# The second layer's image tokens made once for all four batches, 16 columns at a time

**Profile.** How to read it: one execution, slowest core, us unless ns; L and a number is a source line. 1 busy time by engine, 2 the same in 40 slices (tenths; PEclk the granted TensorE clock), 3 DMA queues, 4 the chain that set the end, 5 groups by cost and what they waited for, 6 DMA issues and landing times.

```text
span 1676.4 us, 25931 instructions
## 1 busy us (share of the span) xinstructions
PE 1580.9 (94%) x7968; PEld 1190.7 (71%) x7968; DVE 1280.6 (76%) x3552; ACT 1096.5 (65%) x2323; POOL 560.3 (33%) x1313
## 2 busy tenths in 40 slices
PE   6899999999999999999999999999999999999993
PEld 3565489999456459999756537999965654899981
DVE  3698279898789538899779835999887982798985
ACT  1697278886388537888438926888726872788860
POOL 0243034443044214444214403444403430344430
PEclk9899999999999999999999999999999999999995
DMA  9010310010311221001121122000030113000100
GB/s 316 22 44 16 113 56 25 20 36 1 114 34 39 78 69 54 20 20 31 51 73 40 45 90 75 20 21 24 22 113 23 41 31 113 15 25 20 36 1 16
DMA packets 65953, 83.90 MB, mean 50 GB/s; under 512 B 29188, under 2 KB 36628, under 8 KB 65816
## 3 DMA queue, kind: packets, MB, share of 16 engines
q1 hardware_dynamic: 63144, 77.11, 15.6%
q10 hardware_dynamic: 2672, 5.13, 0.9%
HBM read 41.49 MB, written 34.10 MB: 45 GB/s over the span
## 4 chain that ended last, share of the span: by engine, by line
PE 75%; DVE 10%; ACT 8%; issue 3%; DMA 1%; SPq 1%; POOL 1%; POOLq 0%; ACTq 0%; DVEq 0%
PE ps_w L1006 41%; PE ps_s L1006 16%; PE ps_t L1006 11%; PE ps_b L1006 5%; ACT probs L577 3%; DVE probsT_low L758 3%; DVE row_max L822 2%; PE ps_b L1140 2%; ACT probsT_high L558 2%; ACT probsT L566 2%; DVE probs L846 1%; DVE stat L831 1%; ACT probs L592 1%; PE ps_m L1006 1%; DMA slots<-out_all 1%
## 5 line engine op out<-in xcount | busy, mean ns | idle before, releaser
L558 ACT ACTIVATE probsT_high<-ps_t 128x512 fp32r<-128x512 f32 x640 | 384.3, 600 | 101.6 <-PE ps_t L1006 101.5
L758 DVE TENSOR_TENSOR probsT_low<-probsT,probsT_high 128x512 fp32r<-128x512 f32 x560 | 385.0, 688 | 39.4 <-ACT probsT L566 34.6
L566 ACT ACTIVATE probsT<-ps_t 128x512 f32<-128x512 f32 x640 | 387.2, 605 | 0.0
L1006 PE MATMUL ps_w<-gram,probsT_high 128*128 128x416 f32 (+2 forms) x1280 | 383.1, 310 | 0.0
L1006 PE MATMUL ps_w<-gram_low,probsT_high 128*128 128x384 f32 (+2 forms) x1280 | 352.1, 304 | 0.0
L485 POOL TENSOR_SCALAR exp_bias<-row_max 128x1 f32<-128x1 f32 x320 | 136.8, 428 | 544.7 <-DVE row_max L822 544.7
L592 ACT ACTIVATE probs<-ps_s,exp_bias 128x508 f32<-128x508 f32 x320 | 220.9, 691 | 130.6 <-POOL exp_bias L485 89.6
L1006 PE MATMUL ps_s<-slots 96*128 96x512 f32 x640 | 281.1, 481 | 21.2 <-DVE row_max L773 9.7
L1006 PE MATMUL ps_t<-slots 98*128 98x512 f32 x640 | 252.2, 415 | 1.8 <-ACT probsT L566 1.4
L1006 PEld LDWEIGHTS ps_w<-gram_low,probsT_high 128*128 128x128 f32 (+1 forms) x1280 | 242.0, 189 | 6.5
L1006 PE MATMUL ps_w<-gram,probsT_low 128*128 128x400 f32 (+2 forms) x1280 | 246.1, 314 | 0.0
(11 more groups left out here) (168 smaller groups left out, 2100.9 us busy)
## 6 DMA issues: line engine op xcount, KB each, us to landing
slots<-parts SPq DMA_DIRECT2D x128, 192.0 KB, 3.3
parts<-probsT_high SPq DMA_DIRECT2D x16, 512.0 KB, 4.0
parts<-probsT_high SPq DMA_DIRECT2D x24, 256.0 KB, 3.7
parts<-probsT_low SPq DMA_DIRECT2D x8, 512.0 KB, 3.4
parts<-x_sb SPq DMA_DIRECT2D x8, 512.0 KB, 3.9
slots<-probsT_high SPq DMA_DIRECT2D x24, 128.0 KB, 3.3
parts<-probsT_low SPq DMA_DIRECT2D x12, 256.0 KB, 3.6
ctx_sb<-in_ctxT ACTq DMA_DIRECT2D x3, 1024.0 KB, 5.5
```

The costliest lines, as they stand in the source:

```text
L558: nc.scalar.activation(probsT_high[1 - par][:, t, :], ps_t[:, t % 2, :], ACT.Exp, scale=SCALE)
L566: nc.scalar.activation(probsT[:, t, :], ps_t[:, t % 2, :], ACT.Exp, scale=SCALE).then_inc(pt_block[l], 1)
L758: nc.vector.tensor_tensor(probsT_low[1 - par][:, t, :], probsT[:, t, :], probsT_high[1 - par][:, t, :].bitcast(F32), ALU.subtract).then_in ...
L1006: return nc.tensor.matmul(out, lhsT, rhs, start=start, stop=stop)
```

**Starting point.**

| what | value |
|---|---|
| median of three runs | 1678.19 us (1675.7 to 1682.73) |
| profiled execution, its own time / its span | 1678.24 us / 1676.4 us |
| PE busy | 1580.9 us (94%) |
| DVE busy | 1280.6 us (76%) |
| ACT busy | 1096.5 us (65%) |
| POOL busy | 560.3 us (33%) |
| chain that ended last, PE's share | 75% |
| mean granted TensorE clock | 0.983 |

**Reference program.**

```python
text_ehs = ehs[:, :-4]                   # ehs: (4, 512, 512)
ip_ehs = ehs[:, -4:]
q, k_t, v_t = heads(x @ W_q), heads(text_ehs @ W_k), heads(text_ehs @ W_v)
probs_t = softmax(q @ k_t.T * scale)
text_out = probs_t @ v_t
k_ip, v_ip = heads(ip_ehs @ W_k_ip), heads(ip_ehs @ W_v_ip)
qsem = l2norm(probs_t @ text_ehs)
sem = qsem @ l2norm(ip_ehs).T
probs_ip = softmax(q @ k_ip.T * scale + 0.5 * sem) * spatial_mask
ip_out = probs_ip @ v_ip
out = (text_out + ip_out) @ W_out + b_out + x
```

**Modification.** A new input holds the 16 image tokens of all batches side by side, `[E, 16]`; SyncE loads it with the weights. In batch 0, after layer 0's heads, TensorE makes the keys, squared norms and values of all 16 tokens in one bank; ScalarE copies them out. In each batch `keys` copies that batch's four key columns into the bank of each channel block by one product with the identity. `ip_context` is gone from the filling step, with its two VectorE copies; TensorE's wait ahead of the first head is now for the last Gram block and the last value block. The values are stored to DRAM once, by SyncE, late in layer 1 of batch 0.

```diff
+            sp.dma_start(ctx_ip[:, :, :], ctx_ipT.rearrange("(k p) t -> p k t", p=P)).then_inc(ctx_ip_in, 16)
             load_small("o1", wo1, weights_in)
...
+            def store_ip_values():
+                sp.wait_ge(ip_in, 1)
+                sp.sem_inc(passed, 1)
+                sp.dma_start(vip_dram, vip[:, :]).then_inc(vip_stored, 16)
...
                 split_and_loaded(b, b, 1, ("k1", "q1"))
+                if b == 0:
+                    store_ip_values()
                 repeat_ip_values(b)
...
+            def image_tokens():                      # ScalarE
+                act.wait_ge(ip_done, 1)
+                for m in range(CBN):
+                    nc.scalar.activation(k_ip[0:CB[m], m, :], ps_m[0:CB[m], IPS * m:IPS * m + IPS], ACT.Copy)
+                nc.scalar.activation(ip_norm2[:, :], ps_m[:, IPS * CBN:IPS * CBN + IPS], ACT.Copy)
+                nc.scalar.activation(vip[:, :], ps_m[0:IPS, P:P + C], ACT.Copy).then_inc(ip_in, 1)
...
                 def context_done():
-                    wait_freed(act, b, "vip", 0)
-                    act.dma_start(vip_dram, vip[:, :]).then_inc(vip_stored, 16)
                     if ahead:
                         act.wait_ge(stored["q1"], STORES * (b + 1))
                         load_ctx(act, b + 1)
...
-                if second:
-                    ip_context(b)                    # VectorE
...
                     by_keys(b, "v1", "v1", 3)
-                    ip_context(b)                    # TensorE
...
-            def ip_context(b):
-                pe.wait_ge(ip_sq_in, b + 1)
-                over_e(free_bank(b, "ipn", 0)[:, 0:IPN], lambda e: ones[:, :].to_broadcast([P, P]), lambda e: ip_sq[:, e, :]).then_inc(job_done, 1)
-                over_e(free_bank(b, "vip", 0)[0:IPN, 0:C], lambda e: ctx_sb[:, e, TEXT1:T], lambda e: w_big["vi1"][:, e, :])\
-                    .then_inc(job_done, 1)
+            def image_tokens():                      # TensorE
+                pe.wait_ge(ctx_ip_in, 16)
+                pe.wait_ge(ip_sq_in, 1)
+                for m in range(CBN):
+                    over_e(ps_m[0:CB[m], IPS * m:IPS * m + IPS], lambda e: w_big["ki1"][:, e, m * P:m * P + CB[m]],
+                           lambda e: ctx_ip[:, e, :])
+                over_e(ps_m[:, IPS * CBN:IPS * CBN + IPS], lambda e: ones[:, :].to_broadcast([P, P]), lambda e: ip_sq[:, e, :])
+                over_e(ps_m[0:IPS, P:P + C], lambda e: ctx_ip[:, e, :], lambda e: w_big["vi1"][:, e, :]).then_inc(ip_done, 1)
+
+            def image_keys(b, m):
+                pe.wait_ge(ip_in, 1)
+                return mm(bank("k1", m)[0:CB[m], TEXT1:T], ident[0:CB[m], 0:CB[m]], k_ip[0:CB[m], m, IPN * b:IPN * b + IPN], True, True)
...
-                    over_e(out[0:CB[m], text:T], lambda e: w_big[split][:, e, cols], lambda e: ctx_sb[:, e, text:T])\
-                        .then_inc(job_done, 1)
+                    last = image_keys(b, m) if name == "k1" else \
+                        over_e(out[0:CB[m], text:T], lambda e: w_big[split][:, e, cols], lambda e: ctx_sb[:, e, text:T])
+                    last.then_inc(job_done, 1)
...
                 run_heads0(step0, pe, b)
                 pe.wait_ge(weights_in, WEIGHTS)
+                if b == 0:
+                    image_tokens()
                 keys(b, "k1", "ki1", TEXT1)
...
                 def before_use():
-                    wait_freed(pe, b, "vip", 0)
+                    wait_freed(pe, b, "g", TB - 1)
+                    wait_freed(pe, b, "v1", TB - 1)
```

More of the change, by code:

```diff
@@ L17 @@
 IPN = 4
+IPS = BATCH * IPN
 TEXT1 = T - IPN
@@ L78 @@
     + [("v1", t, "A") for t in range(TB)]
-    + [("ipn", 0, "D"), ("vip", 0, "D")]
     + NEXT
@@ L83 @@
 )
-LATE = [("g", i) for i in range(TB)] + [("v1", t) for t in range(TB)] + [("ipn", 0), ("vip", 0)]
+LATE = [("g", i) for i in range(TB)] + [("v1", t) for t in range(TB)]
 BETWEEN = [("v0t", 0)] + [("v0i", t) for t in range(TB)] + [("tr1", m) for m in range(CBN)] + [("y", m) for m in range(CBN)]
@@ L98, with build @@
 CREDIT1 = 2 * CREDIT
-def build(nc, xT, ctxT, mask, wq0, wk0, wv0, wki0, wvi0, wo0, bo0, wq1, wk1, wv1, wki1, wvi1, wo1, bo1, outT):
+def build(nc, xT, ctxT, ctx_ipT, mask, wq0, wk0, wv0, wki0, wvi0, wo0, bo0, wq1, wk1, wv1, wki1, wvi1, wo1, bo1, outT):
     with ExitStack() as ctx:
@@ L111, in build @@
         scratch = {f"{n}{l}": scratch_of[l][:, :, :, :, i, :] for l in range(2) for i, n in enumerate("qk")}
-        vip_dram = nc.dram_tensor("vip_rows", [IPN, C], F32, kind="Internal").ap()
+        vip_dram = nc.dram_tensor("vip_rows", [IPS, C], F32, kind="Internal").ap()
         w_small = {n: sb(f"w_{n}", [P, CBN, C]) for n in ("q0", "o0", "q1", "o1")}
@@ L130, in build @@
         gram_low = sb("gram_low", [P, TB, GA], F32R)
-        ip_sq = sb("ip_sq", [P, EB, IPN])
+        k_ip = sb("k_ip", [P, CBN, IPS])
+        ip_sq = sb("ip_sq", [P, EB, IPS])
         v0_slot = [sb(f"v0_slot{p}", [P, TB, V0S], F32R) for p in range(2)]
-        vip = sb("vip", [IPN, C])
         vip_rep = sb("vip_rep", [P, IPN, C])
@@ L160, in build @@
         root = sb("root", [P, nd + IPN])
-        ip_norm2 = sb("ip_norm2", [P, IPN])
+        ctx_ip = root[:, 0:EB * IPS].rearrange("p (e i) -> p e i", e=EB)
+        ip_norm2 = sb("ip_norm2", [P, IPS])
         rip = sb("rip", [P, IPN])
         fused = sb("fused", [P, nd, IPN])
+        vip = fused[0:IPS, :, :].rearrange("r n i -> r (n i)")
         wide = [probs[i][:, :, :].rearrange("p c s -> p (c s)")[:, 0:nd * D].rearrange("p (n d) -> p n d", d=D)
@@ L196, in build @@
         high_in = sem("high_in")
-        ip_sq_in = sem("ip_sq_in")
+        ctx_ip_in, ip_sq_in = sem("ctx_ip_in"), sem("ip_sq_in")
+        ip_done, ip_in = sem("ip_done"), sem("ip_in")
         stored = {n: sem(f"stored_{n}") for n in scratch}
@@ L406, in store_outputs @@
                     sp.dma_start(outT[b, m * P:m * P + CB[m], :], x1_sb[0:CB[m], m, :]).then_inc(y_out, 16)
+            def store_ip_values():
+                sp.wait_ge(ip_in, 1)
+                sp.sem_inc(passed, 1)
+                sp.dma_start(vip_dram, vip[:, :]).then_inc(vip_stored, 16)
             def repeat_ip_values(batch):
-                sp.wait_ge(vip_stored, 16 * batch + 16)
+                sp.wait_ge(vip_stored, 16)
                 for i in range(IPN):
-                    sp.dma_start(vip_rep[:, i, :], vip_dram[i:i + 1, :].to_broadcast([P, C])).then_inc(vip_rep_in, 16)
+                    row = IPN * batch + i
+                    sp.dma_start(vip_rep[:, i, :], vip_dram[row:row + 1, :].to_broadcast([P, C])).then_inc(vip_rep_in, 16)
             split_and_loaded(FIRST, 0, 0, ("k0", "q0"))
@@ L906, in batch @@
                 links[0] = 0
+                if b == 0:
+                    dve.wait_ge(ctx_ip_in, 16)
+                    nc.vector.tensor_tensor(ip_sq[:, :, :], ctx_ip[:, :, :], ctx_ip[:, :, :], ALU.mult).then_inc(ip_sq_in, 1)
                 run_heads0(step0, dve, b)
@@ L918, in batch @@
                 lows(b, "k1")
-                dve.wait_ge(ctx_in, 16 * b + 16)
-                nc.vector.tensor_tensor(ip_sq[:, :, :], ctx_sb[:, :, TEXT1:T], ctx_sb[:, :, TEXT1:T], ALU.mult)\
-                    .then_inc(ip_sq_in, 1)
                 dve.wait_ge(y_out, 16 * CBN * b + 16)
@@ L941, in batch @@
                 nc.vector.tensor_scalar_max(root[:, 0:nd], stat[:, :, 3], EPS * EPS)
-                nc.vector.tensor_scalar_max(root[:, nd:nd + IPN], ip_norm2[:, :], EPS * EPS).then_inc(ask_root, 1)
+                dve.wait_ge(ip_in, 1)
+                nc.vector.tensor_scalar_max(root[:, nd:nd + IPN], ip_norm2[:, IPN * b:IPN * b + IPN], EPS * EPS).then_inc(ask_root, 1)
                 if ahead:
@@ L948, in batch @@
                 link(b, nc.vector.tensor_tensor(rn, rn, rz, ALU.mult))
+                dve.wait_ge(vip_stored, 16)
                 link(b, nc.vector.tensor_tensor(fused[:, :, :], o1[:, :, A1:A1 + IPN], rn.to_broadcast([P, nd, IPN]), ALU.mult))
@@ L1229, in step1 @@
                     by_keys(b, "v1", "v1", 3)
-                    ip_context(b)
                 if use:
                     gram_product(3)
-            def ip_context(b):
-                pe.wait_ge(ip_sq_in, b + 1)
-                over_e(free_bank(b, "ipn", 0)[:, 0:IPN], lambda e: ones[:, :].to_broadcast([P, P]), lambda e: ip_sq[:, e, :]).then_inc(job_done, 1)
-                over_e(free_bank(b, "vip", 0)[0:IPN, 0:C], lambda e: ctx_sb[:, e, TEXT1:T], lambda e: w_big["vi1"][:, e, :])\
-                    .then_inc(job_done, 1)
+            def image_tokens():
[9 more added lines that the diff above has]
+                return mm(bank("k1", m)[0:CB[m], TEXT1:T], ident[0:CB[m], 0:CB[m]], k_ip[0:CB[m], m, IPN * b:IPN * b + IPN], True, True)
             def keys(b, name, split, text, ms=range(CBN)):
@@ L1336 @@
         "ctxT": np.asarray(ctx_2048).transpose(0, 2, 1),
+        "ctx_ipT": np.asarray(ctx_2048)[:, TEXT1:, :].transpose(2, 0, 1).reshape(E, IPS),
```

**After the run.** About level: a run takes 0.49% less time than it did.

| | before | after |
|---|---|---|
| median | 1680.88 us (8 runs, 1674.95 to 1682.73) | 1671.63 us (8 runs, 1667.08 to 1673.87) |
| ratio | | 0.9951, 95% interval 0.9939 to 0.9963 |
| profiled execution / its span | 1678.24 / 1676.4 us | 1672.8 / 1671.0 us |
| PE busy | 1580.9 us | 1574.3 us |
| PE's share of the chain that ended last | 75% | 56% |

The change is worth 9.25 us by the medians and 5.4 us by the two profiled spans. The ratios of the experiments are to further runs of the kernel before, at a median of 1680.2 us (14 runs) and, for the last experiment, of 1680.42 us (7 runs).

A forecast was written before the change was run, and what follows sets the result against it. The prediction took TensorE as the limit where the change acts. Its terms, 7.6 + 10.5 - 5.8 - 1.5, summed to 10.8 us less, giving 1667.5 us, range 1661 to 1674.

The forecast's parts named there:

- Keys: four batches, 1.9 us each: Key products of each batch: 2.5 us of 4-column products give way to 0.6 us of identity products, saving 7.6 us in all.
- Filling step: 2.6 us a batch: Before layer 1's first large products: norms, values and a VectorE wait go, until GpSimd's split ends last; saves 10.5 us in all.
- Batch 0: all 16 columns in 5.8 us: Between layer 0's last head and the keys: twenty products, priced as one batch's of before, 2.5 + 3.3 us, added once.
- One more load at the start: 1.5 us: At the start: SyncE's extra load of 64-byte rows, ahead of stores the first scores wait for, adds 1.5 us.
- The way to a slower time: Small-row load delays first heads 10 us, VectorE holds layer 1's pipeline: 1686 us; chance of over 0.5% slower 0.05.

The follow-up runs named there:

- the last experiment: The changed kernel with batch 0's block of small products cut from 40 instructions to 10, using only the first 128 of 512 context channels: 1665.36 us, ratio 0.9912.

**Why the prediction was nearly right, and where it missed.**

The prediction was 1667.5 us from 1678.2, 10.8 us less; measured were 1671.63 us and 9.25 us less (ratio 0.9951, 0.9939 to 0.9963). The main cause of the gain is what was forecast: small products and a wait that stood in TensorE's path in each of four batches are gone. In the traces the time from layer 1's first scores to its first large product is 2.5 us shorter in each batch, 10.05 us in all, and the keys are 1.55 us shorter in a batch without a drop of the clock; 8.9 us more in batch 0 stand against it. With the norms and values alone made once the kernel took 1672.89 us, with the keys alone 1672.47 us, and with the norms' and values' products put back, unused, 1677.8 us.

That the forecast time is near is in part luck. With the sizes that the traces show, its own sum comes to 6.2 + 10.05 - 9.85 - 0 = 6.4 us less, or 5.0 with what layer 1's heads gave back, and not 10.8. The two profiled spans are 5.4 us apart; why the medians are 9.25 us apart isn't shown.

**Keys: four batches, 1.9 us each.** Right in kind, a little large. The keys piece fell from 14.9 to 13.35 us, 1.55 us a batch: the identity products take 3.3 us in four batches, 0.8 us a batch where 0.6 was forecast. The other 0.15 us lies between busy time, which the forecast took, and time in the path.

The Trainium skill, page "TensorE: Matmul & The Clock Gate", section "LDWEIGHTS (loading the stationary operand)", says that a load's time goes with its columns, about P / 1.2 ns. An estimate from it is 107 ns for 128 columns, 53 for 64 and 89 ns on average for the keys' 24 instructions; this case has 0.10 us (2.42 us for 24, in the kernel with the block behind dense products). In the kernel before 24 such instructions of 4 columns took 2.5 us, so 16 columns cost no more than 4.

**Filling step: 2.6 us a batch, not the whole 4, as GpSimd's split of the values would end last.** Right, in size and in cause. Measured 2.5 us in each of the four batches (26.22 to 23.71 us). After the change TensorE's first large product starts 0.1 us after GpSimd's split ends. With the products back, their results unused, 1.7 us of the 2.5 return; the other 0.83 was TensorE's wait for VectorE's copy (0.82 us in the timeline of the kernel before).

**Batch 0: all 16 columns in 5.8 us.** This step failed. It priced the block by products that had run at full clock in the kernel before; it took 9.85 us, nearly all of it at half clock. At full clock the price was about right: an estimate from 2.42 us for the keys' and 1.06 us for the norms' instructions, measured behind dense products, and 2.26 us for eight of the values' in the kernel before is 5.7 us. The clock fell to 0.50 at about 161.4 us, 0.7 us into the block, which stood right behind layer 0's last head, where TensorE had waited 0.52, 0.23 and 0.77 us between its last pieces. It was back at 171.6 us, 1 us into the text products of 508 columns. In the kernel before those products came at once behind the same waits, and the clock stayed at 1.00. With the small products right behind the waits the clock fell in the profiles of five kernels out of five; with 508-column products there, in three cases out of 23. How long it stays down isn't settled by the block either: in the kernel with the products put back the same 40 instructions took 8.74 us, and the clock came back before their end. With eight dense instructions ahead of the block its first 32 instructions ran at full clock, the last eight mostly at half, and the kernel took 1666.91 us; with the block cut from 40 instructions to 10 the clock was back some 6 us sooner, and the kernel took 1665.36 us.

The Trainium skill, page "TensorE: Matmul & The Clock Gate", section "HAM oscillation — how this bites in real kernels", tells of a clock that falls in TensorE's waits, so that the next piece of work starts cold. This case's trace agrees in that most short drops lie at the gaps between stages: the one at 453.2 us in the kernel before comes behind a wait of 1.47 us. It also shows a drop, in the kernel with the block behind dense products, at 167.1 us, where PE had read busy without a break since 160 us.

**One more load at the start: 1.5 us.** It cost nothing: the transfer for the first scores landed at 35.10 us instead of 35.33.

**Not in the prediction.** Layer 1's heads took 0.1 to 0.7 us longer in each batch, 1.4 us in all, with the chain of waits now more on VectorE (24% of the span, 10% before); that the one is due to the other isn't shown. And the profiles carry short drops of the clock, at the same places but not in each of them, 1.2 to 1.7 us each. The way to a slower time that the prediction named, a slow start and a pipeline that gives the 2.5 us a batch back, didn't come: the start was no slower, and the pipeline gave back 1.4 of 10 us.

**What stays open.** The profiled spans differ by 5.4 us, the medians by 9.25. The short drops are of that size: the runs of the kernel before spread over 8.6 us, from 1674.74 us at a mean granted clock of 0.986 to 1683.3 us at 0.980. Runs at the same clock, 0.982, are at 1679.1 to 1680.7 us before (seven runs) and at 1670.14 and 1671.13 us after, 8 to 10.5 us apart. But this doesn't price the change: after it a part of the time at half clock is the block's own, and where the drops fall in the unprofiled runs isn't seen. So it is argued and not shown. Why a drop comes at a given gap in one execution and not in the next wasn't tried. Nor is it explained why the two halves alone save 7.3 and 7.7 us against a median of 1680.2, and both together no more than 9.25. The half clock in the joint block accounts for some 4 us of it. Another part can lie at the end of the program, where TensorE stands idle for some 24 us and the clock is at 0.50 in every profile: for 34 us before and after the change, but for 27 us with either half alone, and what follows the last large product took 44.6 and 44.9 us there, and 42.4 and 42.5 us here. With one profile of each kernel it is open whether that goes with the kernel or with the execution.

**What to carry to other kernels.**

Work that doesn't depend on the loop is worth taking out of TensorE's path even when it is small, but price what comes in its place at the clock that it will find there: here a run of small products behind a gap cost 9.85 us instead of 5.8, and eight dense instructions put ahead of it gave 3.15 of that back. When a producer is taken away, look for the wait that ends last after it; here it left 2.5 of 4 us. And where single runs spread as much as the change is worth, compare the stages of two traces before the spans: here the filling steps of one trace agree to 0.02 us, and a drop of the clock shows as a step of 1.2 to 1.7 us in one stage.

**What the runs showed of the hardware.**

- The granted clock was at 0.50 for about 10 us (161.4 to 171.6) in a stretch where TensorE's rows read 2.00 busy of 2.00 us: an engine that the profile shows as busy can be at half clock, and only the column PEclk tells.
- At half clock eight instructions of 16 columns took 1.89 us and at full clock 1.06; eight of 320 columns and 16 stationary ones 4.4 us, against 2.26 us for eight with 4 stationary ones at full clock in the kernel before.
- The clock can come back while only small products run: in the kernel with the products put back it did so at 172.2 us, inside the block. And it can stay at 0.50 under dense work: with the keys alone made once, products of 508 columns ran at half clock for 5.8 us.
- One more load, of 512 rows of 64 bytes, made SyncE reach its first store 2.4 us later (23.82 us instead of 21.40), and yet the transfer that the first scores wait for landed no later (35.10 us instead of 35.33).
